# Attention of one transformer layer in half steps of 626 queries, with the sums of the softmax taken from the rows of the maxima

**Profiler page.** One profiled execution on the slowest core, in us unless ns is written; L12 is line 12 of the kernel. 1 busy time (PEld: TensorE's weight loads), 2 busy tenths in 40 slices (PEclk: granted clock), 3 DMA queues, 4 the chain that ended last, 5 costly groups with the idle time before them and its releaser, 6 DMA issues.

```text
span 1105.9 us, 13769 instructions
## 1 busy us (share of the span) xinstructions
PE 999.7 (90%) x4909; PEld 727.7 (66%) x4909; DVE 744.1 (67%) x1363; ACT 367.7 (33%) x380; POOL 180.0 (16%) x151
## 2 busy tenths in 40 slices
PE   2969999999999999899999999999999989985993
PEld 1835565657888875787677666666676656784771
DVE  7467878775128467524778888787888864673687
ACT  2211110111121210311155555555655567223550
POOL 4420000000400051004063100000000200004562
PEclk9989999999999999899999999999999999965997
DMA  7210000000200011577504302020320204423450
GB/s 233 76 38 1 1 1 0 1 1 1 76 1 1 1 39 38 167 209 255 142 31 133 95 2 72 1 72 1 72 58 15 76 1 146 185 84 107 135 162 15
DMA packets 24300, 75.82 MB, mean 69 GB/s; under 512 B 5083, under 2 KB 5091, under 8 KB 21940
## 3 DMA queue, kind: packets, MB, share of 16 engines
q1 hardware_dynamic: 20164, 63.58, 18.4%
q0 software_dynamic: 4080, 11.48, 3.6%
HBM read 54.31 MB, written 22.62 MB: 70 GB/s over the span
## 4 chain that ended last, share of the span: by engine, by line
PE 69%; DVE 20%; ACT 7%; issue 2%; DMA 0%; DVEq 0%; ACTq 0%; POOLq 0%; SPq 0%
PE W L780 10%; PE N L710 9%; PE W L721 8%; PE W L937 7%; PE W L839 6%; DVE piece_max L1612 5%; PE N L796 4%; DVE pr_l L1695 3%; PE W L917 3%; PE W L916 3%; PE N L885 3%; ACT pr L1199 3%; ACT pr_h L1201 3%; PE N L1066 2%; PE W L710 2%
## 5 line engine op out<-in xcount | busy, mean ns | idle before, releaser
L1612 DVE TENSOR_REDUCE piece_max<-N 128x1 f32<-128x512 f32 (+2 forms) x240 | 134.2, 588 | 39.3 <-PE N L886 38.4
L1695 DVE TENSOR_TENSOR pr_l<-pr,pr_h 128x1250 fp32r<-128x1250 f32 x80 | 122.8, 1534 | 37.2 <-ACT pr_h L1201 36.8
L1199 ACT ACTIVATE pr<-W 128x1250 f32<-128x1250 f32 x80 | 97.3, 1216 | 139.8 <-PE W L917 139.8
L1446 DVE TENSOR_SCALAR hot_src<-iota,edge_t 125x1280 bf16<-125x1280 f16 x177 | 101.2, 572 | 36.0 <-PE W L780 18.8
L780 PE MATMUL W<-hot_src,hot_dst 125*128 125x512 bf16 x531 | 111.4, 352 | 8.6 <-DVE hot_dst L1448 8.6
L1201 ACT ACTIVATE pr_h<-pr 128x1250 fp32r<-128x1250 f32 x80 | 99.9, 1249 | 2.5
L780 PEld LDWEIGHTS W<-hot_src,hot_dst 125*128 125x128 bf16 x531 | 40.0, 99 | 76.5 <-DVE hot_dst L1448 51.2
L604 POOL CAST w_h<-stage 128x2048 fp32r<-128x2048 f32 x8 | 15.3, 1918 | 332.9 <-PE N L710 228.4
L885 PE MATMUL N<-big 128*128 128x512 f32 (+1 forms) x150 | 56.8, 379 | 9.8 <-DVE piece_max L1612 9.3
L839 PE MATMUL W<-act_h,big 128*128 128x512 f32 (+3 forms) x240 | 64.5, 355 | 1.0 <-DVE big L1297 0.9
L937 PE MATMUL W<-pr_l,val_h 128*96 128x512 f32 (+2 forms) x240 | 60.9, 362 | 0.3
(11 more groups left out here) (362 smaller groups left out, 2170.8 us busy)
## 6 DMA issues: line engine op xcount, KB each, us to landing
stage<-in_w_all SPq DMA_DIRECT2D x10, 1024.0 KB, 4.7
qk_dram<-big SPq DMA_DIRECT2D x32, 320.0 KB, 4.4
experts<-in_w_experts SPq DMA_DIRECT2D x8, 1024.0 KB, 6.9
big<-qk_dram SPq DMA_DIRECT2D x20, 320.0 KB, 8.0
stack_x<-qk_dram SPq DMA_DIRECT2D x12, 320.0 KB, 7.7
big<-qk_dram SPq DMA_DIRECT2D x5, 640.0 KB, 4.9
acc<-in_x SPq DMA_DIRECT2D x9, 256.0 KB, 5.3
x_dram<-acc SPq DMA_DIRECT2D x9, 256.0 KB
```

The costliest lines, as they stand in the source:

```text
L1199: act.activation(pr[0:r, i % 2, 0:N], o_[0:r, 0:N], ACT.Exp).then_inc(drained["W0"], 1)
L1446: dve.tensor_scalar(hot_src[0:CE, b, 0:NP], iota16[0:CE, :], edge_t[:, 0, bass.ds(c + b, 1)], None, ALU.is_equal)
L1612: dve.tensor_reduce(piece_max[0:r, t, c:c + 1], o_[0:r, 0:min(c1, N) - c0], AX.X, ALU.max) \
L1695: dve.tensor_tensor(pr_l[0:r, i % 2, 0:N], pr[0:r, i % 2, 0:N], pr_h[0:r, i % 2, 0:N].bitcast(F32), ALU.subtract).then_inc(s_plo, 1)
```

**Old kernel.**

| what | value |
|---|---|
| median of three runs | 1105.74 us (1105.12 to 1112.73) |
| the profiled execution | 1107.64 us, span 1105.9 us |
| TensorE busy | 999.7 us (90%) |
| VectorE busy | 744.1 us (67%) |
| ScalarE busy | 367.7 us (33%) |
| GpSimd busy | 180.0 us (16%) |
| chain that ended last | TensorE 69%, VectorE 20%, ScalarE 7% |
| GpSimd cast of 128x2048 float32 to fp32r | 1918 ns |
| granted TensorE clock from 600 to 898.8 us | 0.98 to 1.00 |

**Reference program.**

```python
q = (x @ Wq + bq).reshape(B, S, NH, dh)
k = (x @ Wk + bk).reshape(B, S, NH, dh)
v = (x @ Wv + bv).reshape(B, S, NH, dh)
scores = jnp.einsum('bqhd,bkhd->bhqk', q, k) / jnp.sqrt(jnp.float32(dh)).astype(x.dtype)
attn = jax.nn.softmax(scores, axis=-1)
ctx = jnp.einsum('bhqk,bkhd->bqhd', attn, v).reshape(B, S, D)
sa = ctx @ Wo + bo
x = _layernorm(x + sa, g1, beta1)
...
idx = jnp.argmax(logits, axis=-1)
h = jax.nn.gelu(jnp.einsum('td,edh->teh', t, W1) + b1, approximate=False)
```

**Modification.** The transposed tiles are done in two halves of 626 and 624 queries, 160 half steps. The row pieces have 626 or 624 columns as well; VectorE takes the negated maximum, and ScalarE then runs an exponential over the same piece in PSUM with that as bias and accumulates its sum. From maxima and sums VectorE forms the logarithm of each row's sum (by the bits of the float, then two corrections with an exponential) and puts it into the shift, so the transposed exponentials are already divided. The row pieces run 30 ahead of the half steps, 30 of them beside the value projections. The high and low parts of the values lie side by side, 128 columns, and one product with the high part of the probabilities fills both halves of the rows; a second one takes their low part. The values of a half step come two half steps later, with three buffers of probabilities. GpSimd rounds the probabilities, and adds and splits the context; ScalarE copies the sums of a half out of PSUM, and a DMA shifts the lower 64 rows up. Divisors, inverses and spreading are gone. Twelve of the output projection's parts run beside the last head's half steps.

```diff
--- before.py
+++ after.py
...
+HALVES = [(0, 314, 626), (626, 938, N)]
+STEPS = NH * 2 * T
+AHEAD = 30
+LAG = 2
+LN2 = 0.6931471805599453
...
+        psum = ctx.enter_context(nc.psum_tensor("psum", [P, 4096], F32))
+        slot = {s: psum[:, 512 * b0:512 * b1] for s, b0, b1 in (("W0", 0, 3), ("W1", 3, 6), ("N0", 6, 7), ("N1", 7, 8),
+                                                                ("S", 0, 2), ("R0", 4, 6), ("R1", 6, 8))}
+        turned = psum[:, 1024:2048]
...
+            def context(i, half, k):
+                h, c = divmod(half, 2)
+                p0, (q0, _q, q1) = h % 2 * DH, HALVES[c]
+                a_f = context_f[p0:p0 + DH, h // 2, q0:q1]
+                a_h = act_h[p0:p0 + DH, h // 2, q0:q1]
+                pool.wait_ge(s_phi, i + 1)
+                if k == 0:
+                    pool.wait_ge(s_low[c], 16 * (h + 1))
+                    pool.tensor_tensor(a_f, sums[0:DH, c, 0:q1 - q0], low[:, c, 0:q1 - q0], ALU.add).then_inc(s_ctx, 1)
+                    pool.wait_ge(s_ctx, half + 1)
+                if k == 1:
+                    pool.tensor_copy(a_h, a_f).then_inc(s_chi, 1)
+                    pool.wait_ge(s_chi, half + 1)
+                if k == 2:
+                    pool.tensor_tensor(act_l[p0:p0 + DH, h // 2, q0:q1], a_f, a_h.bitcast(F32), ALU.subtract).then_inc(s_clo, 1)
+                    pool.wait_ge(s_clo, half + 1)
...
+            def prob_hi(i):
+                h, c, t = halves(i)
+                r, w = rows(t), piece_cols(c)[2]
+                wait_drained(pool, ("ST", i))
+                if i >= 3:
+                    pool.wait_ge(s_av, i - 2)
+                pool.tensor_copy(pr_h[0:r, i % 3, 0:w], pr[0:r, i % 3, 0:w]).then_inc(s_phi, 1)
...
+            for i in range(STEPS):
+                prob_hi(i)
+                h, j = divmod(i, 2 * T)
+                if j in (14, 15, 16):
+                    context(i, 2 * h, j - 14)
+                if j in (4, 5, 6) and h:
+                    context(i, 2 * h - 1, j - 4)
...
+            def row_scores(h, a, c):
+
+                st = stack(h)
+                if a == 0 and c == 0:
+                    pe.wait_ge(s_stack[(h + 2) % 3], 80 * (h // 3 + 1))
+                    pe.wait_ge(s_clear, 2 * h + 2 if h < 3 else h + 4)
+                o_ = begin(("row", h, a, c))
+                at0 = piece_cols(c)[0]
+                k0, k1, k2 = HALVES[c]
+                for c0, c1 in ((k0, k1), (k1, k2)):
+                    o_part = o_[0:rows(a), at0 + c0 - k0:at0 + c1 - k0]
+                    pe.matmul(o_part, st[:, Q1, cols(a)], st[:, K1, c0:c1], start=True, stop=False)
+                    last = pe.matmul(o_part, st[:, Q2, cols(a)], st[:, K2, c0:c1], start=False, stop=True)
+                end(last, ("row", h, a, c))
...
             def shifted_scores(i):
-                h, t = divmod(i, T)
+                h, c, t = halves(i)
                 st = stack(h)
-                if t == 0:
+                if i % (2 * T) == 0:
                     pe.wait_ge(s_shift, h + 1)
+                if i == 0:
+                    wait_drained(pe, ("v", T - 2))
                 o_ = begin(("ST", i))
-                for c0, c1 in PIECES:
-                    pe.matmul(o_[0:rows(t), c0:c1], st[:, K1, cols(t)], st[:, Q1, c0:c1], start=True, stop=False)
-                    last = pe.matmul(o_[0:rows(t), c0:c1], st[:, K2, cols(t)], st[:, Q2, c0:c1], start=False, stop=True)
+                at0 = piece_cols(c)[0]
+                q0, q1, q2 = HALVES[c]
+                for c0, c1 in ((q0, q1), (q1, q2)):
+                    o_part = o_[0:rows(t), at0 + c0 - q0:at0 + c1 - q0]
+                    pe.matmul(o_part, st[:, K1, cols(t)], st[:, Q1, c0:c1], start=True, stop=False)
+                    last = pe.matmul(o_part, st[:, K2, cols(t)], st[:, Q2, c0:c1], start=False, stop=True)
                 end(last, ("ST", i))
...
-            def values(i, between):
-
-
-                h, t = divmod(i, T)
+            def values(i):
+
+
+                h, c, t = halves(i)
                 r = rows(t)
-                if t == 0:
-                    begin(("AV", h))
                 if i == 0:
                     pe.wait_ge(s_vl, T)
-                    pe.wait_ge(s_vpad, 1)
-                    pe.wait_ge(s_ppad, 2)
-                o_ = slot["W1"]
+                    wait_drained(pe, ("v", T - 1))
+                if t == 0 and i:
+                    pe.wait_ge(s_avout, i // T)
+                at0, at1, w = piece_cols(c)
+                parts = ((at0, 512), (512, at1))
                 pe.wait_ge(s_phi, i + 1)
-                for n, (a, b) in enumerate(((val_h, pr_h), (val_l, pr_h), (val_h, pr_l))):
-                    if n == 2:
-                        pe.wait_ge(s_plo, i + 1)
-                    for c0, c1 in PIECES:
-                        last = pe.matmul(o_[0:DH if a is val_l else DH + ZR, c0:c1], a[0:r, t, h, :],
-                                         b[0:r, i % 2, c0:c1], start=t == 0 and n == 0, stop=t == T - 1 and n == 2)
-                    if n == 2:
-                        if t == T - 1:
-                            end(last, ("AV", h))
-                        else:
-                            last.then_inc(s_av, 1)
-                    for key in between[2 * n:2 * n + 2] if n < 2 else between[4:]:
-                        narrow(key)
-
-            wh, wl = weights(W_V)
-            for t in range(T):
-                end(rows_product(begin(("v", t))[0:rows(t), 0:D], act_h, act_l, cols(t), wh, wl), ("v", t))
-                for a in (2 * t, 2 * t + 1):
-                    for c in range(len(PIECES)):
-                        if a < T:
-                            narrow(("max", 0, a, c))
-                if t == T // 2:
-                    narrow(("turn", 0))
-            for i in range(UNITS + 1):
-                keys = narrow_jobs(i) if i < UNITS else []
-                if i < UNITS:
-                    shifted_scores(i)
-                    for key in keys[0:2] if i else keys:
-                        narrow(key)
-                if i:
-                    values(i - 1, keys[2:])
+                for c0, c1 in parts:
+                    pe.matmul(turned[:, c0:c1], val[0:r, t, h, :], pr_h[0:r, i % 3, c0 - at0:c1 - at0], start=t == 0,
+                              stop=False, skip_group_check=True)
+                pe.wait_ge(s_plo, i + 1)
+                for c0, c1 in parts:
+                    last = pe.matmul(turned[0:DH, c0:c1], val[0:r, t, h, 0:DH], pr_l[0:r, i % 3, c0 - at0:c1 - at0],
+                                     start=False, stop=t == T - 1, skip_group_check=True)
+                last.then_inc(s_av, 1)
...
+            for i in range(STEPS + LAG):
+                if i < STEPS:
+                    shifted_scores(i)
+                    for piece in rows_at(i):
+                        row_scores(*piece)
+                    if i % (2 * T) == 17 and i // (2 * T) + 1 < NH:
+                        turn(i // (2 * T) + 1)
+                if i >= LAG:
+                    values(i - LAG)
...
+            def context_out(half):
+
+                at0, at1, w = piece_cols(half % 2)
+                act.wait_ge(s_av, (half + 1) * T)
+                if half >= 2:
+                    act.wait_ge(s_ctx, half - 1)
+                if half < 2 * NH - 1:
+                    act.activation(sums[:, half % 2, 0:w], turned[:, at0:at1], ACT.Copy).then_inc(s_avout, 1)
+                else:
+                    act.activation(low[:, 1, 0:w], turned[DH:P, at0:at1], ACT.Copy).then_inc(s_avout, 1)
+
+            def context_low(half):
+                c, w = half % 2, piece_cols(half % 2)[2]
+                act.wait_ge(s_avout, half + 1)
+                act.dma_start(low[:, c, 0:w], sums[DH:P, c, 0:w]).then_inc(s_low[c], 16)
+
+            def row_exps(h, a, c):
+
+                at0, at1, w = piece_cols(c)
+                g = pieces.index((h, a, c))
+                s_, _n = jobs[("row", h, a, c)]
+                r = rows(a)
+                act.wait_ge(s_rmax, g + 1)
+                act.activation(slot[s_][0:r, at0:at1], slot[s_][0:r, at0:at1], ACT.Exp, bias=piece_neg[0:r, h % 2, a, c:c + 1],
+                               accum_out=piece_sum[0:r, h % 2, a, c:c + 1]).then_inc(drained[s_], 1)
...
-            for i in range(UNITS):
-                h, t = divmod(i, T)
+                for piece in rows_beside_values(t):
+                    row_exps(*piece)
+            for i in range(STEPS):
+                h, c, t = halves(i)
+                j = i % (2 * T)
                 r = rows(t)
+                at0, at1, w = piece_cols(c)
+                if i >= 12 and j in (2, 12):
+                    context_out((i - 12) // T)
                 o_ = wait_filled(act, ("ST", i))
-                if i >= 2:
-                    if (i - 2) % T == T - 1:
-                        wait_filled(act, ("AV", (i - 2) // T))
-                    else:
```

(171 more changed lines are left out.)

379 lines of the change are left out of this document (194 added, 185 removed).

**Estimate beforehand.** It took TensorE, VectorE and ScalarE, level near 1.8 us a half step, 2.0 us with waits, as the bound. Half steps 310 us instead of 371 (61 less), value stage 5 more, the end 12 less: 1,037 us, range 1,008 to 1,068.

**After the run.** Change in run time: -0.53%.

The changed kernel takes 1,101.5 us (median of 9 runs, 1,098.8 to 1,103.3), the kernel before 1,106.4 us on the same chip: ratio 0.9947, interval 0.9925 to 0.9968. Of the 69 us that were forecast, 5 came.

A forecast was written before the change was run, and what follows sets the result against it.

The forecast's parts named there:

- three engines level near 1.8 us a half step: Half steps: TensorE 1.7 us, VectorE 1.8, ScalarE 1.6 to 1.8; with waits 2.0 us expected.
- its 0.2 us for waits: Half steps: waits between the three engines, lifting a half step from near 1.8 us to 2.0 us.
- Its sum for ScalarE: Half step on ScalarE: two exponentials at 0.6 to 0.7 us each, about 0.2 us for the sum, together 1.6 to 1.8.
- the sum left out: All half steps: 130 at 2.0 us, 260, and the last 30 at about 1.65 us, 50; 310 us instead of 371.
- The smaller terms: Value stage ahead: 5 us more for 15 tiles of row scores; behind the last product: 12 us less without inverse and spreading.
- The way to the other side: Half steps: chain serialises with GpSimd's context rounds, 2.45 us each, kernel near 1,125 us; slower by over 1% given 0.03.
- the forecast's other terms: Outside the half steps: value stage before 5 us more, inverse and spreading behind the last product 12 us less.
- the likeliest case: Whole kernel: 1,037 us, with 2.0 us for 130 half steps; faster by over 1% given 0.93.

**Why the prediction was wrong.**

The forecast was 1,037 us, 69 us faster; the kernel took 1,101.5 us, 5 us faster. The direction was right, the size was not.

**The main cause.** GpSimd's rounds, that is its add of each head's context, the split of that into high and low part, and its adds of the residual, cost 48 us: with them on 2 columns the kernel took 1,053.6 us. Some 12 of these belong to the residual adds (estimated from the heads beside which they run), which the kernel before had as well. The rounds cost mostly by what they read, not by the time they take. In this kernel a GpSimd instruction that reads SBUF and VectorE's low part, which has two inputs in SBUF, ran one after the other: a low part takes 0.80 us alone and took up to 2.15 us when a GpSimd add was under way. With the rounds replaced by fills of the same destinations, which read nothing, the kernel took 1,066.9 us, so 35 of the 48 us came back, and the 23 low parts that began behind a fill took 0.80 to 0.81 us. For each half of a head the fills kept GpSimd busy 0.3 to 0.7 us less than the rounds, so 5 to 10 of the 35 us may be its time.

The Trainium skill says on the page "SBUF — State Buffer", section "Who interferes with whom", that a VectorE instruction with two SBUF inputs contends with a GpSimd instruction that reads SBUF, not with one that only writes it. The same page of the Trainium skill says in the section "SBUF: two separate sides" that whichever of the two starts first has the shared ports for its whole instruction. The trace agrees: low parts that began ahead of a GpSimd instruction took 0.80 us on average, those that began behind one 1.26 us, those behind fills 0.80 to 0.81 us.

The lengthened low parts are the smaller part of the loss: in all they are 28 us above 160 times 0.80 us, and 13.5 us with the rounds on 2 columns. The rest lies in what waited behind them and behind other blocked instructions; it was not measured one by one. From the first half step to the last, 364 us in the changed kernel and 320 us with the rounds on 2 columns, TensorE's idle time fell from 53 to 29 us and its busy time from 311 to 291 us, for the same products at a mean granted clock of 0.93 and then 0.99. So of the 44 us about 24 were waits, and about 20 products that took longer at the lower clock that followed the waits.

**The step that failed: three engines level near 1.8 us a half step, 2.0 us with their waits.** That made 310 us for the 160 half steps (130 at 2.0 us, 30 at 1.65 us); they took 364 us, 2.28 us each. The step asked of GpSimd only whether its rounding fits into a half step, and by its own time it does: 0.71 us of 1.73. It put the context and residual rounds at nothing, and of its 0.2 us for waits it named none of VectorE's low part for what GpSimd reads. Its sum for ScalarE doesn't come out either: twice 0.6 to 0.7 us and 0.2 us are 1.4 to 1.6 us, not 1.6 to 1.8. The two exponentials and the read of the sum measured 0.69, 0.75 and 0.20 us.

Counting what GpSimd and VectorE can't do at the same time would have warned. Per head that is 20 low parts of 0.80 and 20 roundings of 0.71, 30.2 us; two context halves at 3.8 us (1.5, 0.7 and 1.5, each where nothing stood beside it); and the multiply of the shift, 1.5 us. That sums to 39 us (worked out, not measured) in a head whose 20 undisturbed steps take 35. Head 4 took 45.1 us, and heads 1 and 2, with residual adds, 52.4 and 51.3 us. But the sum by itself isn't what set the time. With GpSimd's rounding on 2 columns it falls to some 29 us, and head 4 still took 43.8 us; with the rounds on 2 columns it falls to some 33 us only, and head 4 took 40.1 us. Which instruction is blocked, and who waits behind it, counted for more; how much each single block cost stays open.

**The second cause, which the sum left out: the turn.** At the end of a head TensorE transposes the shift of the next head through PSUM. That takes a place in the ring of two row slots, so there the next row piece waits for the piece of the same step, and maximum, shift and first scores of the next head wait in line. Without it, and without VectorE's two small instructions that take it out of PSUM, the kernel took 1,087.1 us, 14 us less; with the rounds on 2 columns too, 1,034.3 us (one run), 19 us less than with the rounds alone on 2 columns. The pauses also cost clock: from 763.0 to 768.5 us, behind pauses of 2.0 and 1.5 us on TensorE, the granted clock was 0.50, that is 1.2 of 2.4 GHz, and products came every 0.26 us in place of 0.15. Over head 4 it was 0.92; with the rounds on 2 columns 1.00. The kernel before had 1.00 on average over its tiles.

**What held.** Columns set TensorE's part: products of 312 and 314 columns came every 0.15 us, and an undisturbed half step took 1.73 us, forecast 1.7 to 1.8. The low part took 0.80 us (forecast 0.77), the maximum 0.80 (0.84), the exponential 0.69, the row exponential with its sum 0.95. With the rounds on 2 columns and the turn left out the half steps went at 1.88 us, under the 1.94 that the forecast comes to (310 us for 160), and the kernel took 1,034.3 us (one run), 3 us from the forecast. So the sum was that of a kernel without the rounds and without the turn; that it came so near is in part luck, for in that run the half steps began some 12 us later than before, not 5, and took 301 us, not 310.

**The smaller terms.** Ahead of the half steps 15 us were lost, not 5. TensorE waited 8.5 us there for row slots, and 3.9 us for the slots of the maxima in the kernel before; the rest was not tried. Behind the half steps 13 us were won, forecast 12.

**The way to the other side.** It named the right engine: rounding, low part and context rounds in a row, 2.45 us a half step and 1,125 us (with the forecast's other terms 392 us of half steps come to 1,120). At 2.28 us measured, the truth lay nearer to it than to the likeliest case, though it put the cost down to the length of the chain and not to reads that exclude one another. A slower kernel, where it led, was given 3%; what came, within 1% of the time before, was given 4%.

**What the profile before had already shown.** The chain that ended last, of the kernel before, between 861 and 882 us:

```profile
...
861.20 1.46 DVE pr_l L1695
...
876.93 3.08 DVE pr_l L1695
...
```

```profile
...
872.82 5.87 POOL L606 TENSOR_TENSOR wo_l<-stage,wo_h 128x2048 fp32r<-128x2048 f32 x1
...
```

The first two rows are the same instruction of VectorE; the second took twice as long while GpSimd split a block of weights (872.82 to 878.69 us). Three more, at 584.43, 596.84 and 608.05 us, each began 0.1 to 0.4 us behind a residual add of GpSimd and took 2.28, 2.45 and 2.27 us. The mean of the low part, 1,539 ns, hides that; its longest ones show it. A mean was scaled to the new width and so lost the one sign of what the new work would do.

**What to carry to other kernels.**

Before work goes to GpSimd, count what it reads in SBUF together with VectorE's instructions that have two inputs in SBUF as the work of one engine, and compare that sum with the step; writing only, or VectorE reading PSUM, didn't count here. A sum that fits isn't enough (29 us fitted into 35, and the head still took 43.8 us): look for the instructions on VectorE that can be held up, and for who waits in line behind them. Look at the longest instance of an instruction, not only at its mean, and at what ran beside it. And an extra job in a ring of two buffers cost 14 us here, so count all the jobs of a ring, not only its usual ones.

**What the runs showed of the hardware.**

A blocked low part ended 0.66 to 0.67 us behind the GpSimd instruction that blocked it (for one, 754.66 to 755.33 us; the same for all 38 that took over 0.9 us), sooner than its 0.80 us by itself. GpSimd was blocked in turn: its rounding of 624 columns took 1.17 us behind a low part (754.73 us), 0.71 without. The blocking also hits the smallest instructions: a VectorE operation on 10 columns with two inputs in SBUF took 0.57 us beside GpSimd's high part of the context (756.16 us), 0.17 us without.
